# Unread TensorE products in six more waits, rank products ahead of the scores, and statistics after the key copies

**Profile.** One profiled execution on the slowest core, in us unless ns is written; L12 is line 12 of the kernel. 1 busy time (PEld: TensorE's weight loads), 2 busy tenths in 40 slices (PEclk: granted clock), 3 DMA queues, 4 the chain that ended last, 5 costly groups with the idle time before them and its releaser, 6 DMA issues.

```text
span 916.5 us, 17216 instructions
## 1 busy us (share of the span) xinstructions
PE 817.5 (89%) x6086; PEld 616.7 (67%) x6087; DVE 635.7 (69%) x1582; ACT 501.8 (55%) x947; POOL 267.9 (29%) x297
## 2 busy tenths in 40 slices
PE   4589989999999999868889899999997898789997
PEld 3446646666666565546666688788886777579997
DVE  6799999999999999444554656676667534444543
ACT  2576656677767676203664767677766543212321
POOL 1232202221111112020664754656433221202121
PEclk9999999999999999995997999999998787889999
DMA  8021221111111100000102212121231121421110
GB/s 238 19 76 53 68 77 50 64 49 49 49 50 50 48 32 32 0 19 1 48 6 49 50 42 55 28 56 32 53 72 28 31 49 30 176 104 39 35 48 2
DMA packets 38554, 47.11 MB, mean 51 GB/s; under 512 B 27842, under 2 KB 31727, under 8 KB 38138
## 3 DMA queue, kind: packets, MB, share of 16 engines
q1 hardware_dynamic: 36461, 43.26, 17.0%
q0 software_dynamic: 1728, 2.59, 0.9%
q10 hardware_dynamic: 288, 0.25, 0.1%
HBM read 37.13 MB, written 19.96 MB: 62 GB/s over the span
## 4 chain that ended last, share of the span: by engine, by line
PE 68%; DVE 11%; ACT 7%; issue 4%; POOL 2%; DMA 1%; POOLq 0%; SPq 0%; DVEq 0%; ACTq 0%
PE psum L635 16%; PE psum L1037 6%; PE psum L646 6%; PE psum L892 5%; PE psum L1050 4%; PE psum L726 3%; PE psum L611 3%; PE psum L904 3%; PE psum L881 3%; PE psum L774 2%; PE psum L600 2%; ACT gel L1215 2%; DVE wmapT L1384 2%; PE psum L701 1%; PE psum L918 1%
## 5 line engine op out<-in xcount | busy, mean ns | idle before, releaser
L635 PE MATMUL psum<-wmapT,hpix 126*96 126x400 f32 x512 | 191.2, 514 | 1.3 <-DVE samp L1391 1.3
L1384 DVE TENSOR_TENSOR wmapT<-wmapT,tentx 126x800 f32<-126x800 f32 (+1 forms) x128 | 136.1, 1064 | 6.6
L1104 ACT ACTIVATE wmapT<-pall,pixneg 126x800 f32<-126x800 f32 (+1 forms) x128 | 119.1, 955 | 20.1 <-POOL pall L462 19.7
L635 PEld LDWEIGHTS psum<-wmapT,hpix 126*96 126x96 f32 x512 | 79.8, 165 | 72.6 <-issue 69.7
L462 POOL PARTITION_BROADCAST pall<-prowx x16 | 32.5, 2030 | 282.4 <-issue 245.5
L1375 DVE TENSOR_SCALAR wmapT<-wmapT 126x800 f32<-126x800 f32 (+1 forms) x128 | 82.9, 648 | 1.3 <-ACT wmapT L1104 0.6
L646 PE MATMUL psum<-wdcn,samp 128*104 128x192 f32 x384 | 67.6, 334 | 11.2 <-issue 10.8
L646 PEld LDWEIGHTS psum<-wdcn,samp 128*104 128x104 f32 x384 | 62.8, 174 | 15.1 <-issue 14.9
L1307 ACT ACTIVATE hT<-psum 128x768 f32<-128x768 f32 x20 | 16.2, 812 | 81.6 <-PE psum L1037 81.6
L1037 PE MATMUL psum<-xgT,w1s 96*128 96x128 f32 x480 | 58.6, 284 | 0.0
L1037 PEld LDWEIGHTS psum<-xgT,w1s 96*128 96x128 f32 x480 | 58.1, 200 | 0.2 <-DVE xgT L1764 0.2
(11 more groups left out here) (238 smaller groups left out, 1685.7 us busy)
## 6 DMA issues: line engine op xcount, KB each, us to landing
slots_in<-in_empty SPq DMA_DIRECT2D x15, 686.0 KB
w<-in_e_w SPq DMA_DIRECT2D x16, 576.0 KB, 7.6
xcol<-in_xcol SPq DMA_DIRECT2D x32, 189.0 KB, 3.4
rel_scratch<-se SPq DMA_DIRECT2D x16, 375.4 KB
rel<-rel_scratch SPq DMA_DIRECT2D x64, 31.7 KB
xg<-slots_in SPq DMA_DIRECT2D x20, 98.0 KB, 1.9
wdcn<-in_dcn_w SPq DMA_DIRECT2D x1, 1152.0 KB
raw<-in_f_w SPq DMA_DIRECT2D x2, 576.0 KB, 8.7
```

Of the source, the lines that this page charges most:

```text
L635: m = mm(samp_ps[b % 2][:C1, 0:TAPS * POS], hpix[t % 3][:, b, k, :], wmapT[t % 2][:, k, b, :, :], start=(k == 0), stop=(k == NK - 1))
L1104: nc.scalar.activation(wmapT[t % 2][:n, k, b, :, :], pall[t % 2][:n, 0, b, :, :], ACT.Abs, bias=pixneg[:n, 1 + k:2 + k]).then_inc(absy_rea ...
L1384: v.tensor_tensor(w, w, tentx[:n, b, :, :], ALU.mult).then_inc(map_ready, 1)
```

**Starting point.**

| What | Value |
|---|---|
| Median of three executions | 910.79 us (908.71 to 916.63) |
| Profiled execution: its own time, its span | 919.24 us, 916.5 us |
| TensorE busy (matmul) | 817.5 us, 89% |
| VectorE, ScalarE, GpSimd busy | 69%, 55%, 29% |
| Chain that ended last | TensorE 68%, VectorE 11%, ScalarE 7% |

**Reference program.**

```python
h = tokenizer(x)                                  # (64, 25, 192), then a class token: 26 tokens
h = h + attn0(layernorm(h))                       # 12 heads of 16, q and k normalised per head
h = h + ffn0(layernorm(h))                        # int4-like rounding, 192 -> 768 -> 192
h = h + attn1(layernorm(h))                       # q @ k + q @ rel_emb, softmax, @ v, projection
logits = layernorm(h) @ Ws + bs                   # attn1, router: what the change acts beside
routes = argmax(softmax(logits))
h = h + take(gelu(h1 @ W1[e] + b1[e]) @ W2[e] + b2[e], routes) * max(softmax(logits))
```

**Patch.** TensorE gets unread products in six more places: 8 in iteration -1 ahead of the queries and keys of tile 2; 2 or 6 ahead of the turn of the quantised tokens in iterations 15 and 16; 6 ahead of the turn of the last tile's heads; 4 ahead of the turn of the block-1 queries once attention 0 is over; 4 ahead of the second quarter of the probabilities' turn in iterations 17 to 19, behind two waits moved there; and 10 more (22 in place of 12) ahead of the first slots. In `scores1`, for the first two tiles, the products stand ahead of the waits for ScalarE and go to bank 4, 6 in place of 4. `rank` moves ahead of `scores1` except in the drain. On VectorE the statistics of attention 0's output (`stats`) come after the copies of queries and keys.

```diff
--- before.py
+++ after.py
@@ -869,12 +869,12 @@
                 m.then_inc(S["pT_tr"], 1)
 
             def scores1(t):
+                after(pe, "qT_evac1", t + 1)
+                if t < 2:
+                    stay_busy(6)
                 after(pe, "gel_ready", t + 4)
                 after(pe, "exp_ready", t + 6)
                 after(pe, "se_ready", t)
-                if t < 2:
-                    stay_busy(4, 6)
-                after(pe, "qT_evac1", t + 1)
                 after(pe, "ke_ready", t + 1)
                 for c in range(H // 2):
                     for r in range(2):
@@ -962,14 +962,20 @@
                         scores0(a + 1, c)
                 if has(b + 3):
                     turn_tokens1(b + 3)
+                if has(q) and not has(a + 1):
+                    stay_busy(2 if has(a) else 6)
                 if has(q):
                     turn_quant(q)
                 if a + 3 in (0, 1):
                     stay_busy((1, 12)[a + 3])
+                if a + 3 == 2:
+                    stay_busy(8, 3)
                 if has(a + 3):
                     queries_keys0(a + 3)
                 if has(a + 2):
                     values0(a + 2)
+                if has(a) and not has(a + 1):
+                    stay_busy(6)
                 if has(a):
                     turn_heads(0, a)
                 if has(a + 2):
@@ -980,11 +986,19 @@
                     project_hidden(p)
                 if has(a):
                     project0(a)
+                if has(b + 2) and not has(a):
+                    stay_busy(4)
                 if has(b + 2):
                     turn_qk1(b + 2)
                 if has(b):
                     turn_probs(b, 0)
+                    if has(b + 2) and not has(q):
+                        after(pe, "gel_ready", b + 6)
+                        after(pe, "se_ready", b + 2)
+                        stay_busy(4, 6)
                     turn_probs(b, 1)
+                if has(d) and not (has(b) and not has(a)):
+                    rank(d)
                 if has(b + 2):
                     scores1(b + 2)
                 if has(b):
@@ -1004,9 +1018,9 @@
                     stay_busy(1 if has(b + 2) else 3)
                 if has(b):
                     turn_heads(1, b)
-                if has(d):
-                    rank(d)
                 if has(b) and not has(a):
+                    if has(d):
+                        rank(d)
                     stay_busy(3)
                 if has(b):
                     project1(b)
@@ -1019,7 +1033,7 @@
             mm(bank[1][:TT, 0:E], tri[:, 1, :], hsum[NT % 2][:], start=True, stop=True).then_inc(S["count_ready"], 1)
             stay_busy(12)
             pe.wait_ge(S["owner_ready"], 1)
-            stay_busy(12)
+            stay_busy(22)
 
             def turn_slots(j, q):
                 pe.wait_ge(S["xn_ready"], j + 1)
@@ -1694,10 +1708,11 @@
                     scale_out(p)
                 if has(a):
                     residual(0, a)
-                    stats(a)
                 if has(b + 2):
                     queries_out(b + 2)
                     keys(b + 2)
+                if has(a):
+                    stats(a)
                 if has(a + 3):
                     head_norm(a + 3)
                 if has(q):
```

**After the run.** Run time went down by 1.5%.

The changed kernel took 896.4 us (median of 4 executions, 894.9 to 900.85); the kernel before took 913.71 us on the same chip. The ratio is 0.9852 with a 95% interval of 0.9812 to 0.9893, some 13.5 us of 911. All ratios here leave out executions that lie over 1.5% above the fastest of the same kernel, and the profiled execution of the kernel before lay 8 us above 910.79 us, which is why the two traces differ by more (916.5 - 895.6 = 20.9 us) than the times do.

The account below looks back on a forecast made before the run. From 430 to 800 us TensorE was taken to bound the kernel, busy nearly throughout, partly only because its clock was low. Clock 11 + first slots 2 + order 3 - exposed products 4 = 12 us, so 899 us, range 890 to 908.

Parts of the forecast that it names:

- The mechanism: Fill and drain: low clock sets in behind TensorE waits of 1.61 us and 2.47 us, which the change fills.
- The clock's gain: Four low-clock stretches at 484 to 500, 732 to 740 and 764 to 772 us: 14 us lost, 11 counted as won.
- Other dips in the drain are shorter: Drain: low-clock stretches besides 732 to 740 and 764 to 772 us were called shorter; no size was given.
- the 2.47 us wait: TensorE's wait at 706 us, behind which the low clock was said to set in; the change fills it.
- The dip at 484 us: 484 to 500 us at 0.61 and 0.54 of full clock, 3.1 and 3.7 us lost, tied to the 1.61 us wait.
- The time of added products that would not fit into waits: Drain: 42 more products, 11 us of work; about 4 us exposed, above all ahead of the block-1 queries' turn.
- The new order on VectorE: Statistics moved behind query and key copies release the qT wait earlier; it cost 6.0 us in 11 times, 3 counted.
- uncover one ahead of the projection: Rank products fill a short wait ahead of the scores and uncover one ahead of the projection: zero in sum.
- The first slots of the experts: 10 added products, 2.6 us, ahead of the first slots; perhaps 2 us won if the first experts start at full clock.
- the 2.42 us wait: TensorE's idle time ahead of the first slots, where 10 added products, 2.6 us, were to stand with nothing lost.
- The forecast way to the slow side: Clock falls all the same, exposed products cost 8 us, order gives 3 us: 916 us; slower by over 1%, chance 0.05.

**Why the prediction was right in time and wrong in three of its terms.**

Main cause. The gain is TensorE's clock in the drain, iterations 15 to 21, where the pipeline runs out of tiles, and it comes from the work of 42 unread products of 512 columns that now stand in TensorE's waits. The mean granted clock of that stretch rose from 0.83 to 0.98 of full clock, and the stretch shrank from 102.9 to 92.4 us. Over eight kernels this stretch falls into two sets:

| What the kernel has | drain, us | granted clock | whole kernel, ratio |
|---|---|---|---|
| before the change | 102.9 | 0.83 | 1 |
| new order alone | 102.7 | 0.85 | 0.9998 |
| products of fill and first slots alone | 102.4 | 0.85 | 0.9996 |
| the whole change, its products 8 columns wide | 103.3 | 0.83 | 0.9939 |
| the 42 drain products alone | 91.2 | 1.00 | 0.9872 |
| all products, old order | 92.8 | 0.98 | 0.9827 |
| the whole change | 92.4 | 0.98 | 0.9852 |
| the whole change but for 8 products in the fill | 92.3 | 0.98 | 0.9842 |

The drain is 10 to 12 us shorter just where its products are full-sized, and only those kernels are faster by over 1%. Cut to 8 columns, with every instruction and wait in place, they bring nothing in the drain (that kernel's 0.6% is not firm: over all executions its median, 913.09 us, is above the 910.97 us of the kernel before). The whole change gains 13.5 us by the ratio and 10.5 us in the drain; the 3 us between are within the interval.

The mechanism was forecast rightly: waits of TensorE let its clock fall to the lower level, and products in them hold it up. By the Trainium skill, "TensorE: Matmul & The Clock Gate", section "The HAM clock gate", the lower clock of 1.2 GHz is the default and the array's activity lifts it to 2.4 GHz; the traces agree, 0.83 with narrow products against 0.98 with wide ones at the same 736 matmuls in the drain. The total, 12 us of gain to 899 us, was close to the measured 13.5 us and 896.4 us. Its terms were not:

- The clock's gain was put at 11 us, out of 14 us lost in four windows of 8 us: 6.8 us in the fill, at 484 to 500 us, and 7.2 us in two dips of the drain, at 732 and 764 us. The drain was under-sized: the whole stretch lost 17.5 us (102.9 us at 0.83) and got 15.6 us of it back. "Other dips in the drain are shorter" left them out, and one of them, 708 to 716 us at 0.60, was as deep as the one at 732 us. It is this one that follows the 2.47 us wait to which the prediction tied the drain's low clock; 732 us comes behind a wait of 1.68 us, and 764 us behind two of 0.81 and 1.28 us.
- The fill was over-sized. The products of the fill and of the first slots, alone, gave 0.9996 (0.9971 to 1.0021). The dip at 484 us had been taken as the sure consequence of a wait of 1.61 us; with the drain's products alone that wait stands twice (1.62 us each) and the clock stays at 1.00, and the changed kernel, with the wait filled, still has one at 436 us. The same section of the Trainium skill says that the moment of the switch varies from run to run. The dips of the fill, at 412, 436, 468, 484 or 500 us in one kernel or another, fit that, though one trace of each kernel doesn't show it; the mean granted clock of the kernel before, over 22 executions, does vary, from 0.946 to 0.967. The error on the drain and the error on the fill worked against each other, so that the total came this close is in part luck.
- The time of added products that would not fit into waits was put at 4 us: the size fits. The 42 products took 11.5 us (unread products 20.7 us, 9.3 us before), and TensorE's idle time went down from 13.6 to 7.4 us. So about 6 us of them fell into idle time and some 5 us stood on the path, against 15.8 us that the rest of the drain's work got shorter.
- The new order on VectorE was to shorten TensorE's wait for the turned queries (qT), worth 3 us: not there. With the order alone the kernel measured 0.9998, and five iterations of the full pipeline took 95.3 us, 95.6 us before. In the full pipeline of the changed kernel the wait for qT fell by 3.5 us while the one ahead of the projection rose by 3.0 us and the one ahead of the scores by 1.1 us. The prediction had seen that moving the rank products would "uncover one ahead of the projection" and put their sum at zero; the wait uncovered is about as large as the one that went. No run moved the rank products and the statistics one without the other.
- The first slots of the experts, 2 us: in the traces 2.5 us (19.5 us before, 17.0 us after, for the same work), but with the products of the fill and the first slots alone the whole kernel showed none of it. The added products there did not fit into the 2.42 us wait, as the 34 unread ones took 10.4 us: the slots start 0.7 us later, and the time is won by the first expert products behind them, 5.62 us in place of 8.87 us.

The forecast way to the slow side, the clock falling although the waits are filled, did not come about in the drain: no window there but one, at 0.79, is below full clock.

**What to carry to other kernels.**

Where an engine's clock follows its activity, price the lost clock over the whole stretch, length times (1 - granted clock), not by its worst windows: here the many short dips weighed more than the two that were counted. Fill waits where the dips come back in every trace (here the drain, 102.4 to 103.3 us long in the four kernels without the 42 wide products) and distrust a dip seen in one trace of a stretch where the waits are marginal. A short piece of work that already stands in a wait is free there; moved into another wait it uncovers the first, and a swap of two waits of 0.4 us won nothing.

**What the runs showed of the hardware.**

Short waits, one behind another, were enough to bring the lower level back again and again: up to iteration 21 none of TensorE's waits in the drain of the kernel before was longer than 2.47 us, and the mean granted clock was 0.83. 42 narrow products in these waits left it at 0.83; 42 wide ones brought it to 0.98 to 1.00.
